# Merged first loads, earlier fetches, token-major root-mean-square layers and a changed attention fill in a one-core macaron network

### Which function is being tuned?

```python
x = x + 0.5 * L0_ffn(ln(x))       # ternary weights, gelu(x @ W1.T + b1) @ W2.T + b2
x = x + L0_attn(ln(x))            # gated scan over tokens
x = x + 0.5 * L0_ffn(ln(x))
x = x + 0.5 * L1_ffn(ln(x))       # 8 experts, one per token
x = x + L1_attn(ln(x))            # causal attention, 16 heads of width 8, twice:
#   y  = softmax(q k^T / sqrt(8), causal) v ;  e = v[1:] - y[:-1]
#   y2 = softmax(q[1:] k2[:-1]^T, causal) e ;  out = proj(y) + proj(y2)
x = x + 0.5 * L1_ffn(ln(x))
x = x + 0.5 * L2_ffn(ln(x))       # ternary, each product behind a division by the row's rms
#   rms = sqrt(sum(h*h)) / sqrt(d) ; h = h / (rms + 1e-8)
x = x + L2_attn(ln(x))            # 16 heads of width 64, distance bias
x = x + 0.5 * L2_ffn(ln(x))
x = x + 0.5 * L3_ffn(ln(x)); x = x + L3_attn(ln(x)); x = x + 0.5 * L3_ffn(ln(x))
```

### What was edited?

The four stages at the start become one, `begin`, which also makes the ternary weights of the later root-mean-square layers. The fetches for the scan and for the experts are issued inside the first feed-forward layer. The root-mean-square layers get a function of their own, token-major: the up product gives 128 tokens x 512 features, ScalarE squares and sums in one instruction, four transposes turn each tile, and the down product is in plain fp32. In the attention, ScalarE writes the first bf16 part straight from PSUM, the quads' buffers and the first two quads' fetches move into the projection, the rows of ones are set there by GpSimd, the adds of the output's bias move from the projection into the attention, and LEAD goes from 13 to 16.

```diff
+def begin(nc, C, I, E, blank, weights, pairs, X):
+            @block.sync
+                for k in range(len(weights)):
+                    fetch_weights(k)
+                for b in range(BATCH):
+                    sp.dma_start(X[:, b * TPB:(b + 1) * TPB, :], I["L0_attn_x"][b].rearrange("(t p) d -> p t d", p=P)
+                                 ).then_inc(loaded, 16)
+                for dst, src in pairs:
+                    sp.dma_start(dst, src, allow_slow_non_contiguous=True).then_inc(loaded, 16)
+                sp.wait_ge(numbered, 1)
+                for n in "ab":
+                    sp.dma_start(E.rows[n].rearrange("(j p) w -> p j w", p=P), blank[:, :, :]).then_inc(E.blanked, 16)
+                sp.wait_ge(loaded, 16 * (BATCH + len(pairs)))
...
+                for w in range(NW):
+                    dve.wait_ge(below_ok, w + 1)
+                    dve.scalar_tensor_tensor(out=sign[:, w, :], in0=raw[:, w, :], scalar=cut[:, w:w + 1], in1=below[:, w, :],
+                                             op0=ALU.is_gt, op1=ALU.subtract).then_inc(signed_ok, 1)
...
+def ffn_rms(nc, C, name, X, xnT, up, down, fetch=None):
+                def up_product(n):
+                    wait(pe, x_low, n // TPC + 1)
+                    wait(pe, gelu_done, n - 1)
+                    for x in range(2):
+                        mm = pe.matmul(p_up[n % 2][:, :], xT[x][:, n * P:(n + 1) * P], up[:, :], start=(x == 0), stop=(x == 1))
+                    mm.then_inc(up_ready, 1)
+                def turn(n):
+                    wait(pe, gelu_done, n + 1)
+                    wait(pe, copied, n - 1)
+                    for m in range(MFF):
+                        mm = pe.transpose(p_turn[n % 2][:, m * P:(m + 1) * P], whole[n % 3][:, m * P:(m + 1) * P], C.ident[:, :])
+                    mm.then_inc(turn_ready, 1)
+                def down_product(n):
+                    g, k = n // TPC, n % TPC
+                    wait(pe, copied, n + 1)
+                    wait(pe, added, g - 1)
+                    for m in range(MFF):
+                        mm = pe.matmul(p_out[g % 2][:, k * P:(k + 1) * P], turned[n % 2][:, m * P:(m + 1) * P],
+                                       down[:, m, :].bitcast(F32), start=(m == 0), stop=(m == MFF - 1))
+                    mm.then_inc(down_done, 1)
...
+                    act.activation(square[n % 2][:, :], whole[n % 3][:, :], ACT.Square, accum_out=sums[:, n:n + 1]).then_inc(squared, 1)
...
                     for a in range(NP):
                         for b in range(BATCH):
                             sp.dma_start(parts[name][a, :, b * H:(b + 1) * H, :].rearrange("d h s -> h d s"),
-                                         split_parts[:, a, n, b * SEQ:(b + 1) * SEQ]).then_inc(sent, 16)
-                sp.wait_ge(sent, 16 * 3 * NP * BATCH)
+                                         split_part(a, n, slice(b * SEQ, (b + 1) * SEQ))).then_inc(sent[n], 16)
+                    if name == "k":
+                        sp.wait_ge(ones_set, 2)
+                        for k in range(2):
+                            sp.wait_ge(sent[k], 16 * NP * BATCH)
+                        fetch_quad(sp, sets, 0)
+                fetch_quad(sp, sets, 1)
+                sp.wait_ge(sent[2], 16 * NP * BATCH)
...
-                    act.activation(full[i % 2][:, :], p[:, i % 2, :], ACT.Identity, bias=bias_s[:, n:n + 1],
-                                   scale=SCALE if n == 0 else 1.0).then_inc(stored, 1)
+                    if i == 2 * NCH:
+                        act.wait_ge(sent[0], 16 * NP * BATCH)
+                    scale, c = SCALE if n == 0 else 1.0, i % NCH
+                    act.activation(full[i % 2][:, :], p[:, i % 2, :], ACT.Identity, bias=bias_s[:, n:n + 1], scale=scale)
+                    act.activation(split_part(0, n, slice(c * CH, (c + 1) * CH)), p[:, i % 2, :], ACT.Identity,
+                                   bias=bias_s[:, n:n + 1], scale=scale).then_inc(stored, 1)
...
-                    chain.step(dve.tensor_copy(split_parts[:, 0, n, col], full[i % 2][:, :]))
...
-                for _ in range(2):
-                    pool.tensor_tensor(X[:, :, :], X[:, :, :], per_feature(out_bias[:, :], NT), ALU.add).then_inc(doubled, 1)
...
-    LEAD = 13
+    LEAD = 16
...
-                wait(sp, set_up, 1)
-                for m in range(SETS):
-                    fetch(m)
+                fetch_quad(sp, sets, 2)
                 send(0)
...
-                    elif what == "Y" and n == 1 and m < QUADS:
-                        errors(m)
+                    if what == "V" and n == TPC - 1 and 1 <= m <= QUADS:
+                        errors(m - 1)
...
-                dve.memset(k_[32:64, :, :, :], 1.0).then_inc(cleared, 1)
-                wait(dve, cleared, 1)
-                dve.memset(k_[96:P, :, :, :], 1.0).then_inc(set_up, 1)
...
+                def fetch_ahead(sp):
+                    fetch_scan(sp, I, G)
+                    fetch_experts(sp, I, E, raw1, raw2)
+                ffn(nc, C, "ffn0a", X, xnT, up, down, b1, b2[:, 0:1], fetch=fetch_ahead)
...
-            ternary_weights(nc, C, "ffn2_w", I["L2_ffn_w_up"], I["L2_ffn_w_down"], 0.0, up, down)
```

More of the change, by code:

```diff
@@ L227, in _ @@
                                            scale=columns[:, 0:1]).then_inc(stored, 1)
[L230 to L239, removed]
-        total = S.ps("total", [P, CH])
[L241 to L246, removed]
+def begin(nc, C, I, E, blank, weights, pairs, X):
+    NW = 2 * len(weights)
+    with Stage(nc, "begin") as S:
+        raw = S.sb("raw", [P, NW, DFF])
+        sign = S.sb("sign", [P, NW, DFF])
+        below = S.sb("below", [P, NW, DFF])
+        rows = S.sb("rows", [P, NW])
+        cut = S.sb("cut", [P, NW])
+        neg_cut = S.sb("neg_cut", [P, NW])
+        steps = S.sb("steps", [P, DIST0 + SEQ], mybir.dt.int32)
+        back = S.sb("back", [P, DIST0 + SEQ])
+        stepped, signed = S.sem("stepped"), S.sem("signed")
+        total = S.ps("total", [P, CH])
+        turned = S.ps("turned", [P, NW, DFF])
+        w_loaded, loaded, made = S.sem("w_loaded"), S.sem("loaded"), S.sem("made")
+        cleared, numbered, tabled = S.sem("cleared"), S.sem("numbered"), S.sem("tabled")
+        own, summed, totalled = S.sem("own"), S.sem("summed"), S.sem("totalled")
+        below_ok, signed_ok, turned_ok = S.sem("below_ok"), S.sem("signed_ok"), S.sem("turned_ok")
         with nc.Block() as block:
@@ new lines, in _ @@
+                sp.wait_ge(loaded, 16 * (BATCH + len(pairs)))
+            @block.gpsimd
+            def _(pool):
+                chain = Chain(pool, made)
+                chain.step(pool.memset(C.ident[:, :], 0.0))
+                chain.step(pool.affine_select(out=C.ident[:, :], in_=C.ident[:, :], compare_op=ALU.not_equal,
+                                              fill=1.0, base=0, pattern=[[-1, P]], channel_multiplier=1))
+                chain.step(pool.memset(C.ones[:, :], 1.0))
+                pool.iota(steps[:, :], pattern=[[-1, DIST0 + SEQ]], base=DIST0, channel_multiplier=1).then_inc(stepped, 1)
+                pool.memset(C.zeros[:, :], 0.0)
+                pool.memset(C.rms_eps[:, :], RMS_EPS)
+                pool.memset(C.neg_half[:, :], -0.5)
+                pool.memset(C.half[:, :], 0.5)
+                pool.memset(C.neg_one[:, :], -1.0)
+                pool.memset(blank[:, :, :], 0.0).then_inc(cleared, 1)
+                pool.wait_ge(cleared, 1)
+                pool.iota(blank[:, :, D].bitcast(mybir.dt.int32), pattern=[[P, NSL]], base=TOK, channel_multiplier=1
+                          ).then_inc(numbered, 1)
+                for e in range(NEXP):
+                    pool.memset(E.rank[:, e:e + 1], float(NEXP - e))
+                for t in range(NT):
+                    pool.memset(E.multiples[:, t:t + 1], float(t * P))
+                for t in range(NSL):
+                    pool.memset(E.tiles[:, t:t + 1], float(t))
+                pool.memset(E.same[:, :, :], 1.0).then_inc(tabled, 1)
+                pool.memset(E.before[:, :], 1.0).then_inc(tabled, 1)
+                pool.wait_ge(tabled, 2)
+                pool.memset(E.same[:, :, 0:1], 0.0)
+                pool.affine_select(out=E.before[:, :], in_=E.before[:, :], compare_op=ALU.is_gt, fill=0.0, base=0,
+                                   pattern=[[1, P]], channel_multiplier=-1)
@@ L257, in _ @@
                 chain = Chain(dve, own)
-                dve.wait_ge(loaded, 32)
-                for w in range(2):
+                dve.wait_ge(stepped, 1)
+                dve.tensor_copy(C.dist[:, :], steps[:, :]).then_inc(signed, 1)
+                dve.wait_ge(signed, 1)
+                dve.tensor_scalar(back[:, :], C.dist[:, :], -1.0, None, ALU.mult).then_inc(signed, 1)
+                dve.wait_ge(signed, 2)
+                dve.tensor_tensor(C.dist[:, :], C.dist[:, :], back[:, :], ALU.max)
+                dve.wait_ge(w_loaded, 16 * NW)
+                for w in range(NW):
```

(166 more changed lines are left out.)

230 lines of the change are left out of this document (54 added, 176 removed).

### Where does the old version spend its time?

One profiled execution on the slowest core, in us unless ns is written; L12 is line 12 of the kernel. 1 busy time (PEld: TensorE's weight loads), 2 busy tenths in 40 slices (PEclk: granted clock), 3 DMA queues, 4 the chain that ended last, 5 costly groups with the idle time before them and its releaser, 6 DMA issues. The chain is left out here.

```text
span 2625.8 us, 38157 instructions
## 1 busy us (share of the span) xinstructions
PE 2072.2 (79%) x13491; PEld 1318.6 (50%) x13491; DVE 1683.8 (64%) x3206; ACT 1264.9 (48%) x2383; POOL 506.2 (19%) x510
## 2 busy tenths in 40 slices
PE   1694556278889997555899999999999974996798
PEld 0353434033333332344566666666666642886688
DVE  2575524687778883247677767777777767546645
ACT  0401411136777775113566666666666641443343
POOL 1000134102111111334321222212122214001000
PEclk9897767679999997676899999999999986998799
DMA  4001111211000100110000000000000020000000
GB/s 78 9 0 41 64 45 51 86 34 32 26 26 26 33 19 2 46 42 15 3 7 5 6 6 5 7 5 7 5 6 6 3 85 29 1 1 1 1 1 17
DMA packets 70022, 57.72 MB, mean 22 GB/s; under 512 B 19504, under 2 KB 61424, under 8 KB 69584
## 3 DMA queue, kind: packets, MB, share of 16 engines
q1 hardware_dynamic: 67342, 50.19, 7.0%
q0 software_dynamic: 2496, 5.13, 0.6%
HBM read 40.05 MB, written 13.93 MB: 21 GB/s over the span
## 5 line engine op out<-in xcount | busy, mean ns | idle before, releaser
L1816 DVE CUSTOM_DVE_ANT_0 mix_h_weights<-mix_h_p_s,mix_h_bias 128x1024 f32<-128x1024 f32 x256 | 312.9, 1222 | 231.5 <-PE mix_h_p_s L1653 181.0
L1347 ACT ACTIVATE mix_a_e<-mix_a_p_e 128x512 f32<-128x512 f32 (+3 forms) x768 | 329.5, 499 | 183.3 <-PE mix_a_p_e L1298 179.5
L1765 ACT ACTIVATE mix_h_weights<-mix_h_weights,mix_h_neg_max 128x1024 f32<-128x1024 f32 x256 | 294.7, 1151 | 89.0 <-DVE mix_h_neg_max L1816 88.6
L1653 PE MATMUL mix_h_p_s<-mix_h_k,mix_h_q 128*128 128x512 f32 x1024 | 332.8, 447 | 3.2 <-POOL mix_h_k L1603 3.2
L1375 DVE TENSOR_REDUCE mix_a_part_max<-mix_a_p_s 128x2 f32<-128x1024 f32 (+1 forms) x256 | 286.4, 1154 | 58.2 <-PE mix_a_p_s L1280 35.4
L1664 PE MATMUL mix_h_p_t<-ident,mix_h_weights 128*128 128x128 f32 x2048 | 265.4, 273 | 0.0
L1653 PEld LDWEIGHTS mix_h_p_s<-mix_h_k,mix_h_q 128*128 128x128 f32 x1024 | 180.9, 190 | 152.5 <-issue 128.8
L1664 PEld LDWEIGHTS mix_h_p_t<-ident,mix_h_weights 128*128 128x128 f32 x2048 | 239.1, 141 | 35.3 <-issue 0.8
L1681 PE MATMUL mix_h_p_y<-mix_h_turned,mix_h_V 128*64 128x512 f32 x1024 | 247.8, 605 | 0.0
L1757 ACT COPY mix_h_turned<-mix_h_p_t 128x512 f32<-128x512 f32 x256 | 149.7, 585 | 170.9 <-PE mix_h_p_t L1664 169.4
L1298 PE MATMUL mix_a_p_e<-mix_a_q,mix_a_k 50*128 50x512 bf16 (+3 forms) x768 | 204.9, 341 | 29.3 <-DMA mix_a_q<-mix_a_max_rows 14.1
(11 more groups left out here) (582 smaller groups left out, 3655.2 us busy)
## 6 DMA issues: line engine op xcount, KB each, us to landing
ffn_raw<-in_L_ffn_W_dram SPq DMA_DIRECT2D x8, 512.0 KB, 6.9
mix_k<-mix_proj_split_parts SPq DMA_DIRECT2D x12, 256.0 KB, 3.3
mix_a_q<-mix_q SPq DMA_DIRECT2D x32, 96.0 KB
mix_a_k<-mix_k SPq DMA_DIRECT2D x32, 96.0 KB
moe_b<-in_L_ffn_b_dram SPq DMA_DIRECT2D x1, 2048.0 KB, 9.5
mix_a_q<-mix_q SPq DMA_DIRECT2D x32, 64.0 KB
mix_a_k<-mix_k SPq DMA_DIRECT2D x32, 64.0 KB
ffn_wo<-in_L_attn_Wo_dram SPq DMA_DIRECT2D x64, 32.0 KB, 2.0
```

What stands on the lines that cost most here:

```text
L1347: act.activation(e[:, (m * NG + n) % 3, j % 2 * 2 + j // 2, 0:w], p_e[at % 3][:, 0:w], ACT.Exp).then_inc(e_done, 1)
L1653: mm = pe.matmul(slot[:, keys], q1[u % 2][:, queries], k[u % 2][:, keys], start=(part == 0), stop=stop, skip_group_check=True)
L1765: act.activation(weights[g % 3][:, :], weights[g % 3][:, :], ACT.Exp, bias=neg_max[:, g % 4:g % 4 + 1], scale=-1.0, accum_out=sums[u % 2][ ...
L1816: dve.tensor_tensor_reduce(weights[g % 3][:, :], p_s[t % 2][:, :], bias[u % 2][:, at:at + SEQ], 1.0, 3.0e38, ALU.add, ALU.min, neg_max[:, ...
```

### What were the times without the change?

| what | value |
|---|---|
| time, median of 3 (lowest to highest) | 2624.46 us (2623.57 to 2625.31) |
| the profiled execution, and its span | 2627.56 us, 2625.8 us |
| mean granted TensorE clock | 0.89 |
| PE busy | 2072.2 us (79%) |
| DVE busy | 1683.8 us (64%) |
| ACT busy | 1264.9 us (48%) |
| POOL busy | 506.2 us (19%) |
| moved by DMA | 57.72 MB |

### What was predicted before the run?

No single engine was taken to bound the kernel where changed: stages behind barriers, engines idle for loads or in serial chains. Gains of 31 + 13 + 22 + 28 + 26 = 120 us, plus some 4 of clock, gave 2500 us, range 2470 to 2532.

### Did it help?

The kernel now needs 6.6% less time.

The changed kernel takes 2448.24 us (median of 4, 2446.53 to 2454.76) against 2624.02 us before on the same chip: ratio 0.9345, 95% interval 0.9324 to 0.9366.

A forecast was written before the change was run, and what follows sets the result against it.

The forecast's parts named there:

- The start: Start of the kernel: one stage, weights fetched first, first normalisation at about 24 us instead of 54.9; 31 us gained.
- The second weight stage: Ahead of the root-mean-square layers: this stage, 13.4 us if like the first, leaves its place; 13 us gained.
- The loads: Scan load and experts' fetch move into the first feed-forward layer: 8 and 18 us gained, less perhaps 4.
- the deduction: First feed-forward layer: perhaps 4 us off the loads' gain, as issuing 4 MB may outlast that layer.
- The start of the attention: Memsets and fetch move into the projection, where VectorE also loses one copy for each part; 23 us gained.
- The steps of the attention: Attention steps: LEAD 16 may shorten a short wait in each step; 5 us gained.
- The root-mean-square layers: Both layers: splitting, folding and strided sums leave VectorE; 38 to 42 us each against 54; 26 us gained together.
- The higher clock: Where idle time goes, a higher clock gains some 4 us.
- The way to a slower kernel: PE at lower level in both root-mean-square layers (+30 us), fetches colliding with blank stores: only 2630 us; slower, chance 0.02.

### Why was the prediction right and wrong?

The direction was right, and by how much was not: 124 us forecast, 176 us measured. What made the kernel faster is idle time of TensorE taken out of a chain of stages: it stood idle 553.6 us of the span before and 400.3 us after. The traces give each piece, 181.0 us of span in all. Two pieces carry the miss: the steps of the attention gave 36.7 us where 5 were forecast, and the root-mean-square layers 43.7 where 26 were. These two were also tried alone in the kernel before, where they gave 30 and 43 us; the other pieces rest on the distances in the two traces.

- **The start** (one stage instead of four, 31 us forecast): the first normalisation begins at 22.4 us instead of 54.9, 32.5 us. Right, and for the stated reason: the first weights are issued at 0.8 us instead of 41.5.
- **The second weight stage** (13 us forecast): 13.6 us. Right. The two weights' work joined the first stage at little cost.
- **The loads** (8 us for the scan, 18 for the experts, less 4 if the issue outlasts the first feed-forward layer): 25.4 us, 7.4 for the scan and 18.0 for the experts. Both sizes were right, and the deduction did not come: the last fetch is issued at 52.4 us, inside the layer, which with its norm takes 39.1 us as before.
- **The start of the attention** (23 us forecast): 24.9 us. From the first memset of the stage to the first maximum it is 0.8 us instead of 25.4. The projection stage hardly shrank, as the prediction did not say: VectorE's parts were done 10 us sooner after the first projected part (25.5 against 35.9 us), 8 us of it on the two instructions that had stood beside GpSimd's adds of the output's bias (the prediction counts only the lost copies); but the idle time behind them grew from 8.3 to 17.0 us, in which SyncE waits for stores and issues the two quads.
- **The steps of the attention** (LEAD 16 "may shorten a short wait in each step: 5 us"): 36.7 us, the largest miss. The step that failed is that the wait for the maxima was taken as the only thing that the new order touches. The prediction passed over one moved call: GpSimd no longer computes the errors where it has to wait for VectorE's divide before it may mask the next group. With that call moved alone, the kernel before took 2607.66 us against 2621.83; with LEAD 16 alone 2607.75; with both 2591.92, so the shares are 14, 14 and together 30 us. With both the steps are 27.3 us throughout, as in the changed kernel, from 29.4 to 31.6 in the first half and 27.7 to 29.5 in the second. Even the LEAD's own share was nearly three times the 5 us. At the full clock the wait for the maxima is worth 0.4 us a step, 6 us in all and much as forecast, and the place of the errors 1.7 us in each of eight steps, 14 us. The rest of what the two edits save, some 12 us, goes with the granted clock, which was 0.94 over many stretches of the steps before, fell to 0.89 in four steps where only the errors were moved, and stayed at 1.00 with both edits from the second step to the last maxima. Both waits stood in the trace of before: TensorE waited 14.1 us for the maxima, 16 times, and 13.5 us for GpSimd's masks, eight of nine times in a step that has the errors.
- **What is left of those 36.7 us** beside the 31.8 us that the two edits save between the first and the last exponential: most of it, 4 us, stands behind the last maxima (35.7 us to the last exponential with both edits alone at clock 0.76, 31.7 us in the changed kernel at 0.95). Why the clock differs there was not tried and stays open.
- **The root-mean-square layers** (26 us forecast): 43.7 us, and 43 us by the function alone in the kernel before (2578.51 against 2621.83). The mechanism was right, VectorE's folding and splitting gave way to PE's work, but both ends of the subtraction, 54 less 38 to 42 us a layer, were mis-sized. The old layer, for whose 54 us the prediction names no row, lasted 56.4 and 56.3 us from its first split to its last add; the new one 35.5 and 34.2 us. PE needs 1.8 us a tile, not 2: the products estimated at 0.9 us take 0.82 from start to start, but the transposes, put at their busy time of 0.60 us, take 0.43, since neighbouring durations overlap. What stands around the 16 tiles is 6.7 and 5.4 us, at the low end of the 6 to 10 allowed. The old form's price lay in the sum of squares: with a quarter of the squares copied in place of VectorE's strided sum (which leaves out the other three quarters) the two layers lost 24.4 us, and 38.0 us with GpSimd's squares cut to a quarter as well.
- **The higher clock** (4 us forecast): every other stretch together is 4.2 us shorter. The match is luck as far as is known: the 4.2 us are spread over the rest of the span, no stretch of it by more than 1.8 us and one of them 1.7 us longer, and that they come from the clock is not shown.
- **The way to a slower kernel** (PE at its lower level in these layers, and fetches that collide with the blank stores): neither came. The granted clock of the new layer was 0.89, against 0.68 of the old one over its whole length: 0.50 in its first 7 us, ahead of which PE had been busy 4.3 of 14 us, and 0.98 in the 29 us behind them, of which PE is busy 27. The DMA engines were 0.92 busy under the first feed-forward layer, and it took no longer.

The Trainium skill, in "SBUF — State Buffer", section "SBUF: two separate sides", states that VectorE and GpSimd share a port pair, which an instruction of GpSimd, or one of VectorE in a two-port mode or with two SBUF inputs (these only against a GpSimd instruction that reads SBUF), holds for its whole length while the other waits. The traces agree: one of VectorE's subtractions in the old layer took 3.69 us instead of 0.68 beside a 3.6 us square of GpSimd, and in the old projection two of its instructions took 4.28 and 4.87 us beside the two adds of the output's bias (9.13 us on GpSimd), instead of 0.42 and 0.69. The share in this case's times was tried in one place: with GpSimd's squares cut to a quarter, VectorE's subtractions in the two old layers took 20.8 us instead of 29.2.

### What carries over to other kernels?

An engine that works through its program in order passes every wait on to what stands behind it (here GpSimd's 2.88 us for a divide left TensorE idle for 1.62 us): put work that no one needs soon behind what others wait for, and when a diff moves one call of such an engine, find its waits in the trace before pricing it at nothing. A short wait of TensorE can cost more than its length: at the full clock the two waits were worth 2.1 us a step, but the steps that had both lasted 2.1 to 4.3 us longer than those with neither, the most in those with a granted clock of 0.94 or 0.95. Busy times of neighbouring products overlap, so a tile on TensorE is priced from start to start. In a chain of stages, idle time at the barriers and serial chains on one engine are worth pricing one by one from the starts of the stages; those terms came out within 3.4 us each.

### What did the runs show of the hardware that was not expected?

With short waits taken out, the granted clock of the steps held 1.00, and with 0.4 us a step left in it stood at 1.00 most of the time, but fell in two pairs of neighbouring steps to 0.89, each step of 30.7 to 31.2 us instead of 27.7. With the wait for the masks left in, 1.7 us a step, it stood at 1.00 for six of those steps and fell to 0.94 in the last two. In the steps just ahead of such a pair the profile shows nothing that differs.

The adds of the bias (128x2048, two in 9.1 us on GpSimd) held VectorE up in the old projection. In the new attention they run from 441.03 us, beside VectorE's maxima, which read PSUM: the first two take 1.29 us there, against 1.33 us before with no add beside them.

In the wider first stage a cast of the distance table took 3.83 us instead of 1.16 while GpSimd cleared the blank rows (2.57 us).
